# Three slots for left copies and sizes, an earlier completing row, and residual and bias laid into PSUM by ScalarE

## What was changed

`near` and `shift` get three slots in place of two, and the waits on the samples go back one step further. The row that completes `samp_dn` of the step before is issued first of the six copies, not last. The output sum leaves VectorE: ScalarE lays the input plus bias into `p_out` ("seed"), TensorE adds the convolution onto it (no matmul has the start flag), and ScalarE copies `p_out` out to `res` ("evacuate"). Both stand at the start of a ScalarE step. The output bias is computed on ScalarE too. SyncE's load waits for the seed, where it waited for the result.

```diff
-NX, NT, NU, NO = 6, 2, 3, 2
+NX, NT, NU, NO = 6, 3, 3, 2
...
-                hold(sp, "sp", out_done, n + AHEAD - NX + 1 + CREDIT)
+                hold(sp, "sp", seeded, n + AHEAD - NX + 1 + CREDIT)
...
+                if s != 0:
+                    sp.dma_start(samp_dn[P - C:P, z, G - 1], samp[0:C, a, 0]).then_inc(dn_last[z], 16)
                 sp.dma_start(samp_up[C:P, a], samp[0:P - C, a]).then_inc(moved[a], 16)
...
                 sp.dma_start(samp_dn[P - C:P, a, 0:G - 1], samp[0:C, a, 1:G]).then_inc(moved[a], 16)
-                if s != 0:
-                    sp.dma_start(samp_dn[P - C:P, z, G - 1], samp[0:C, a, 0]).then_inc(dn_last[z], 16)
...
-                act.wait_ge(samp_done, n - 1 + CREDIT)
+                act.wait_ge(samp_done, n - 2 + CREDIT)
                 nc.scalar.activation(near[:, t, :, :, 2:WP], ring[:, u % NX, :, :, 1:WP - 1], ACT.Copy)
...
+            def evacuate(b, i, u):
+
+                n = b * STEPS + i * U + u
+                act.wait_ge(out_mm, n + 1 + CREDIT)
+                act.wait_ge(stored[u % NO], (uses(b, i, u - 2, NO) + 1) * STORED)
+                nc.scalar.activation(res[:, u % NO], p_out[:, :, 0:W], ACT.Copy).then_inc(out_done, 1)
+
+            def seed(b, i, u):
+
+                act.wait_ge(out_done, b * STEPS + i * U + u + CREDIT)
+                nc.scalar.activation(p_out[:, :, 0:W], ring[:, u % NX, MID, :, 1:W + 1], ACT.Identity,
+                                     bias=bias[:, 2:3]).then_inc(seeded, 1)
...
+                if not (fresh and s <= LAG):
+                    evacuate(b, i, u - LAG - 1)
...
+                if not (fresh and s < LAG):
+                    seed(b, i, u - LAG)
+
+                act.wait_ge(samp_done, n - 2 + CREDIT)
                 for k in range(2):
...
-            def conv(dst, conv_no, above, below):
+            def conv(dst, conv_no, above, below, onto=False):
...
-                                                  src[:, g, dx:dx + W], start=(dx == 0), stop=(dx == KW - 1))
+                                                  src[:, g, dx:dx + W], start=(dx == 0 and not onto),
+                                                  stop=(dx == KW - 1), skip_group_check=onto)
...
-                pe.wait_ge(out_done, n + CREDIT)
-                conv(p_out, OUTC, samp_up[:, a], samp_dn[:, a]).then_inc(out_mm, 1)
+                pe.wait_ge(seeded, n + 1 + CREDIT)
+                conv(p_out, OUTC, samp_up[:, a], samp_dn[:, a], onto=True).then_inc(out_mm, 1)
...
-                nc.vector.scalar_tensor_tensor(res[:, u % NO], p_out[:, :, 0:W], bias[:, 2:3],
-                                               ring[:, u % NX, MID, :, 1:W + 1],
-                                               ALU.add, ALU.add).then_inc(out_done, 1)
```

More of the change, by code:

```diff
@@ L173, in conv_kernel @@
         out_done = sem("out_done")
+        out_live = sem("out_live")
+        seeded = sem("seeded")
         held = {"sp": sem("sp_held"), "dve": sem("dve_held")}
@@ L451, in offset_bias, with output_bias @@
                                          bias=raw_bias[:, k:k + 1], scale=0.5).then_inc(off_bias_set, 1)
+            def output_bias(images):
+                act.wait_ge(out_bias_mm, images)
+                nc.scalar.activation(bias[:, 2:3], p_stat[:, 4 + OUTC:5 + OUTC], ACT.Identity,
+                                     bias=raw_bias[:, 2:3], scale=-1.0).then_inc(out_bias_set, 1)
             def chunk_stats(images, q, slot, n_got):
@@ L476, in _ @@
             act.sem_inc(tanh_done[1], CREDIT)
+            act.sem_inc(out_done, CREDIT)
+            act.sem_inc(seeded, CREDIT)
             scale_offsets(1)
@@ L480, in _ @@
             offset_bias(1)
+            output_bias(1)
+            act.wait_ge(out_live, 1)
             lay_left(0, 0, 0, 0)
@@ L491, in step @@
                     stat_load(act, (b + 1) % B, q, u % NS)
+                if not (fresh and s <= LAG):
+                    evacuate(b, i, u - LAG - 1)
                 if s == LAG and not fresh:
-                    act.wait_ge(out_mm, n - LAG + CREDIT)
                     scale_output(b + 1)
-                act.wait_ge(samp_done, n - 1 + CREDIT)
+                    act.wait_ge(seeded, n - LAG + CREDIT)
+                    output_bias(b + 1)
+                if s == LAG:
+                    act.wait_ge(out_bias_set, b + 1)
+                if not (fresh and s < LAG):
+                    seed(b, i, u - LAG)
+                act.wait_ge(samp_done, n - 2 + CREDIT)
                 for k in range(2):
@@ L526, in _ @@
             images(act, step)
+            for late in range(U - LAG, U):
+                evacuate(B - 1, ITERS - 1, late - 1)
+                seed(B - 1, ITERS - 1, late)
+            evacuate(B - 1, ITERS - 1, U - 1)
         @block.tensor
@@ L592, in output @@
                 pe.wait_ge(dn_last[a], (uses(b, i, u, NU) + 1) * LAST)
-                pe.wait_ge(out_done, n + CREDIT)
-                conv(p_out, OUTC, samp_up[:, a], samp_dn[:, a]).then_inc(out_mm, 1)
+                pe.wait_ge(seeded, n + 1 + CREDIT)
+                conv(p_out, OUTC, samp_up[:, a], samp_dn[:, a], onto=True).then_inc(out_mm, 1)
             offset_means(1)
             output_mean(1)
+            pe.wait_ge(tiles_ready, 3)
+            conv(p_out, OUTC, samp_up[:, 0], samp_dn[:, 0]).then_inc(out_live, 1)
             def step(b, i, u, s, fresh):
@@ L608, in step @@
                     group_mean()
-                if s == LAG and not fresh:
-                    output_mean(b + 1)
                 if not (fresh and s < LAG):
                     output(b, i, u - LAG)
+                if s == LAG - 1 and not fresh:
+                    output_mean(b + 1)
                 if s == STEPS - 1:
@@ L666, in variance @@
                 nc.vector.tensor_copy(mean[:, 0:1], p_stat[:, 2:3]).then_inc(mean_ready, 1)
[L668 to L671, removed]
             partition_stats(1)
@@ L675, in _ @@
             variance(1, False)
-            output_bias(1)
             dve.sem_inc(samp_done, CREDIT)
@@ L757, in sample @@
                                         ALU.mult).then_inc(v_xprod, 1)
[L758 to L763, removed]
             def step(b, i, u, s, fresh):
@@ L779, in _ @@
             y_lerp(last, B - 1, ITERS - 1, U - 1)
-            for late in range(U - LAG, U):
-                result(B - 1, ITERS - 1, late)
 def kernel(x, L0_conv_w_off, L0_conv_b_off, L0_conv_w_dcn, L0_conv_b_dcn):
```

## The computation

```python
off = (sigmoid(conv2d(x, w_off, b_off)) - 0.5) * 2.0        # within -1..1 of a pixel
sampled = (v00 * (1 - wy) * (1 - wx) + v01 * (1 - wy) * wx
           + v10 * wy * (1 - wx) + v11 * wy * wx)
out = conv2d(sampled, w_dcn, b_dcn)

x = x + _L0_conv_ref(_gn(x), w_off, b_off, w_dcn, b_dcn)
```

## The kernel as it stood

| | |
|---|---|
| median of 3 runs | 5581.62 us (5576.2 to 5583.72) |
| profiled execution | 5596.5 us, span 5594.3 us |
| TensorE busy | 4797.4 us, 86% |
| VectorE busy | 4491.8 us, 80% |
| ScalarE busy | 3551.4 us, 63% |
| GpSimd busy | 1403.4 us, 25% |
| granted TensorE clock, mean | 0.948 |
| DMA | 1084.88 MB, mean 194 GB/s |

### One profiled run, no edit

How to read it: one execution, slowest core, us unless ns; L and a number is a source line. 1 busy time by engine, 2 the same in 40 slices (tenths; PEclk the granted TensorE clock), 3 DMA queues, 4 the chain that set the end, 5 groups by cost and what they waited for, 6 DMA issues and landing times.

```text
span 5594.3 us, 94838 instructions
## 1 busy us (share of the span) xinstructions
PE 4797.4 (86%) x27996; PEld 2179.8 (39%) x27996; DVE 4491.8 (80%) x3628; ACT 3551.4 (63%) x4638; POOL 1403.4 (25%) x491
## 2 busy tenths in 40 slices
PE   4888888888888888888888888888888888888887
PEld 2333443334433334333433334433343333433333
DVE  7777787878888788778887778888788778887777
ACT  6666656666576665666556665566656666566664
POOL 2222232222222222222222222222222222222222
PEclk9999999999999999999999999999999999999999
DMA  7888878887788877878778887788877888778886
GB/s 231 197 196 197 191 181 198 203 201 193 176 205 205 197 187 179 206 192 199 192 185 190 197 190 189 183 199 206 196 179 184 192 199 201 178 190 201 204 205 162
DMA packets 678175, 1084.88 MB, mean 194 GB/s; under 512 B 118208, under 2 KB 562592, under 8 KB 677792
## 3 DMA queue, kind: packets, MB, share of 16 engines
q1 hardware_dynamic: 636320, 929.92, 70.5%
q10 hardware_dynamic: 41472, 151.01, 9.3%
HBM read 625.91 MB, written 150.99 MB: 139 GB/s over the span
## 4 chain that ended last, share of the span: by engine, by line
PE 45%; issue 22%; SPq 10%; DVE 9%; DMA 7%; ACT 5%; DVEq 0%; ACTq 0%; POOL 0%
PE p_off L557 27%; PE p_out L557 18%; DMA samp_dn<-samp 7%; DVE near L742 3%; DVE samp L719 3%; ACT p_off L508 2%; ACT shift L503 2%; SPq L243 2%; DVE near L732 2%; SPq L290 1%; SPq L292 1%; SPq L291 1%; SPq L285 1%; SPq L284 1%; SPq L304 1%
## 5 line engine op out<-in xcount | busy, mean ns | idle before, releaser
L557 PE MATMUL p_off<-ring,wt 128*64 128x384 f32 x18432 | 3058.6, 487 | 31.1 <-issue 21.6
L557 PE MATMUL p_out<-samp_up,wt 128*64 128x384 f32 x4608 | 1800.0, 546 | 696.7 <-DMA samp_dn<-samp 468.5
L376 POOL TENSOR_TENSOR near<-ring,near 128x1544 f32<-128x1544 f32 x384 | 1340.0, 3489 | 4106.7 <-DVE near L756 4106.7
L557 PEld LDWEIGHTS p_off<-ring,wt 128*64 128x64 f32 x18432 | 1403.0, 137 | 1611.3 <-issue 1464.2
L732 DVE COPY_PREDICATED near<-p_off,ring 128x2292 f32<-128x2292 uint32 x384 | 1057.4, 2754 | 967.3 <-ACT p_off L508 967.0
L557 PE MATMUL p_out<-samp_dn,wt 128*64 128x384 f32 x4608 | 1803.3, 547 | 0.0
L432 ACT ACTIVATE near<-ring 128x2304 f32<-128x2304 f32 x385 | 820.3, 2131 | 998.6 <-DVE samp L719 997.5
L557 PEld LDWEIGHTS p_out<-samp_up,wt 128*64 128x64 f32 x4608 | 676.4, 153 | 1718.4 <-issue 1586.6
L503 ACT ACTIVATE shift<-p_off,bias 128x768 f32<-128x768 f32 x768 | 688.5, 897 | 888.1 <-PE p_off L557 883.9
L508 ACT ACTIVATE p_off<-p_off,bias 128x768 f32<-128x768 f32 x768 | 672.2, 875 | 24.9
L756 DVE TENSOR_TENSOR near<-shift,near 128x1544 f32<-128x1544 f32 x384 | 675.7, 1760 | 0.1
(11 more groups left out here) (47 smaller groups left out, 496.3 us busy)
## 6 DMA issues: line engine op xcount, KB each, us to landing
ring<-in_x SPq DMA_DIRECT2D x3079, 144.0 KB, 3.8
out<-res SPq DMA_DIRECT2D x1536, 96.0 KB, 3.1
stat_in<-in_x ACTq DMA_DIRECT2D x288, 512.0 KB, 4.9
samp_up<-samp SPq DMA_DIRECT2D x384, 289.5 KB, 3.9
samp_dn<-samp SPq DMA_DIRECT2D x384, 289.5 KB, 4.6
samp_up<-samp SPq DMA_DIRECT2D x760, 48.2 KB, 4.6
samp_dn<-samp SPq DMA_DIRECT2D x760, 48.2 KB, 4.7
ring<-in_x SPq DMA_DIRECT2D x36, 512.0 KB, 4.9
```

Source lines behind the costliest of these rows:

```text
L376: nc.gpsimd.tensor_tensor(pair, base, pair, ALU.add).then_inc(v_xlerp, 1)
L557: mm = nc.tensor.matmul(dst[half * HALF:(half + 1) * HALF, g, 0:W], wt[:, conv_no, dx, :], src[:, g, dx:dx + W], start=(dx == 0), stop=(dx ...
```

## On the chip

The kernel now needs 12.1% less time.

The changed kernel takes 4910.18 us (median of 4, 4901.63 to 4919.34) against 5582.67 us before (median of 4): ratio 0.8793, 95% interval 0.877 to 0.8817, so 12% less. Its profiled execution has a span of 4904.1 us.

What follows compares the result with a forecast made beforehand. The DMA was taken as the limit: 13.1 to 13.5 us in steps with statistics, 12.3 in others, mean 13.0; 384 x 13.0 is 4,990, plus about 100 for start and end, 5,090 us, range 4,870 to 5,340.

Steps and rivals of the forecast that it cites:

- its two waits: Left copy waiting for the sum of two steps back; TensorE standing 4.48 us for the lower samples before the output convolution.
- The loop through the left copy: Left copy 2.3, tanh and relu 1.8 and VectorE's instructions close a 13.0 us step; a third slot frees the left copy.
- VectorE's eight instructions: VectorE's share of the 13.0 us step, beside left copy 2.3 and tanh and relu 1.8 us.
- The wait for the row: TensorE stood 4.48 us before the output convolution; issuing the completing row five issues of 0.6 us sooner removes 3.2 us.
- The half-clock stretches: TensorE ran at half clock for some microseconds after its 4.48 us wait; most of this should go with the wait.
- What limits then: DMA transfers after the change: 13.1 to 13.5 us in steps with statistics, 12.3 in the others, 13.0 in the mean.
- The four steps: Steps of 14.3 us with DMA 91.6% busy, read as 13.1 us of transfer a step.
- The second estimate: If the DMA's busy time gives way, ScalarE's work per step limits the kernel, giving 4,850 us.
- ScalarE's bound: ScalarE with two added passes: 12.2 us in steps with statistics, 9.3 elsewhere, some 11.5 in the mean.
- the latter, about 0.8 us: VectorE loses the 1.0 us result sum, but its y difference then waits about 0.8 us for GpSimd's 3.5 us.
- The way to slower: ScalarE stands at a late output convolution's copy-out, delaying tanh and relu: 1.8 us more a step, 5,680 us; slower 0.05.

## Afterwards

### Why the prediction was right in its direction and its two waits, and wrong on the limit

The prediction was 5,090 us, 4,870 to 5,340, faster with 0.92. The kernel took 4,910: within the range, 180 us under the central value and 40 us above the lower end.

**The main cause.** Before the change TensorE was late for two reasons that the change takes away together. The left copy of a step had to wait for the samples of two steps back, which closes a loop of 13.0 us a step; and the output convolution had to wait for one row of the samples, 260 times in 384 steps, and after long waits TensorE ran at half clock. After the change TensorE waits 186 us before the output convolution in place of 697, needs 1,605 us for that convolution in place of 1,800, and 204 of 383 steps take no more than 11.8 us (the commonest 11.6, TensorE's own work). With three slots alone the kernel took 5159 us (ratio 0.931), with the earlier row alone 5160 us (0.929), with both and the output sum left on VectorE 4816 us (0.868): the two account for the whole gain, and 0.931 x 0.929 is 0.865. The third part, ScalarE laying residual and bias and copying the sum out, gives none of it; the whole change stands at 0.879, about 1.3% above the kernel without that part.

**The loop through the left copy** was predicted as 13.0 us a step and as the floor of the kernel before. Right: with the row moved first and two slots kept, 290 of 383 steps are 13.0 us. The prediction puts VectorE's eight instructions into it; in the timeline of before there are seven, from the predicated copy at 3005.82 us to the end of the samples at 3014.64, 8.8 us, which with 2.3 for the left copy and 1.8 for tanh and relu give the 13.0.

**The wait for the row** was predicted as 4.48 us, of which an issue five places earlier takes 3.2. Right in kind: putting the row last again cost the whole change 6% (0.9345 against 0.8793). But the place in the queue was not all. The copy of the row, which took 4.6 us to land in the kernel before (median), took 1.9 with the row moved first alone, and 2.5 with three slots alone, though it was still issued last. From the end of the samples to the landing of the row it was 8.0 us before, 2.1 with the earlier row alone, 5.9 with three slots alone and 3.3 in the whole change (medians). The trace of before shows what may lie on it: the left copy starts when the samples are done, and ScalarE issues the 512 KB load of the statistics at that very moment (at 3014.99 us), 0.2 us after SyncE has begun with the samples' copies (at 3014.80). In that kernel the row took 4.7 us to land in 261 steps with such a load issued in the 4.5 us before it, and 2.4 us in the other 115. With three slots the left copy no longer waits for the samples, and the load goes out earlier (at 1104.88 us in the changed kernel, the copies from 1108.68). That reading rests on the traces; no run moved the load alone. So three slots may act in two ways, through the loop and through the load, and only beside the earlier row, where the steps fell from 13.0 to 11.6 us, is it the loop that is seen to go.

**The half-clock stretches** were predicted to go with the wait. Right: one of the output convolution's matmuls took 546 ns in the mean before and 498 after, those of the offset convolutions 487 and 488, and the granted clock rose from 0.948 to 0.985. After the idle 4.48 us that ended at 3010.44 the matmuls had gone from 0.49 to 0.85 us for about 3 us; the two levels are 2.4 and 1.2 GHz. The Trainium skill, "TensorE: Matmul & The Clock Gate", section "HAM oscillation — how this bites in real kernels", says that pauses of TensorE in mid-kernel let its clock drop back, so that a wait for data costs more than itself. By that rule the trace agrees: 511 us less idle time brought 195 us of busy time with it.

**What limits then** was predicted to be the DMA, at 13.1 us of transfer in a step with statistics, taken from a busy share of 91.6% in four steps; with 12.3 us in the others it gave 13.0 us a step and 5,090 us. This is the step that failed. Measured are (4904 - 100) / 384 = 12.5 us a step, no more in the steps with statistics (12.5 in the mean) than in the others (12.6, the changes of images among them). Two things were wrong in it. The four steps were not a fair sample: over 27 such steps, from 2950 to 3350 us, the two main queues were busy 82.9%, 12.3 us a step, and over the whole span of before 4,464 us, 11.6 us a step. The prediction names that total and then reckons with 13.0 a step, 4,990 us, more than the DMA had been busy for the same bytes. And busy time was read as a fixed amount of work, which it is not: for the same bytes it fell from 4,464 to 4,119 us. With 10.6% of the bytes left out (three quarters of the stores) the time fell by 2.8% only, and nearly all of that by waits of TensorE for the samples' copies. The limit is TensorE, 36 pairs of matmuls at 0.32 us, 11.6 us a step and 4,454 us in all, busy 94% of the span, with steps of 13 to 17 us in between, where it waits for a copy or at the change of images. Close behind are VectorE with GpSimd and ScalarE, 11.5 us each in a full step, and SyncE, whose waits for the samples fell from 952 to 337 us. The second estimate, 4,850 us by "ScalarE's bound" if the DMA's busy time gives way, was 60 us off, but by luck: its own terms, 12.2 us in 288 steps, 9.3 in 96 and 100 for start and end, give some 4,510.

**ScalarE** was predicted at 12.2 us in steps with statistics. Its two new passes take 0.79 and 0.91 us, 1.7 together, not 1.8, and such a step of its work comes to 11.5 us (from the tanh at 1136.55 to that at 1148.31 us, less 0.27 idle), since successive instructions overlap a little. It fits under TensorE's 11.6, barely. What it costs is slack: VectorE's predicated copy waits 651 us for ScalarE's relu in the changed kernel and 198 us where the sum stayed on VectorE, with 4,133 against 3,510 us of work on ScalarE. VectorE had room for its 1.0 us: where it lacks that pass it waits for the relu, or, as in 53 steps of the changed kernel, for GpSimd's interpolation. The prediction had the latter, about 0.8 us, in every step; it is 44 us in all. Of the 86 us by which the span of the whole change is longer, TensorE shows 46 as idle time before the output convolution, 19 as waits for ScalarE's rescaled weights at the change of images, and 16 as busy time. That VectorE's later samples are behind the 46 is argued, not shown.

**The way to slower** named in the prediction was that ScalarE, in its fixed order, would put its new passes into the loop: 14.7 us a step, 5,680 us (384 x 14.7 is 5,645, and 5,745 with the 100 for start and end). It did not happen with three slots. With two slots and all the rest of the change it did: 14.6 us a step, and 5792 us, 4.5% above the kernel before. The parts of the change are thus not independent: the slots are worth 7% by themselves and make the difference between 0.879 and 1.045 beside the copy-out and the seed on ScalarE.

### What to carry to other kernels

Follow a loop over the slots before counting busy time: which instruction waits for which one of how many steps back, and what stands between them in the order of each engine; a third slot took 7% here with no engine's work changed. Issue first the small transfer that the bottleneck waits for, and look at what another queue issues at that same moment. Check a load per step, taken from a few steps, against the total over the span: here 13.0 us a step stood beside a total of 11.6. Work moved to an engine with idle time is not free if it stands between a wait and what the next engine needs: here the move of a 1.0 us pass cost 1.3% with three slots, and 12% with two (1.0445 against 0.9287).

### What the runs showed of the hardware

The busy time of the DMA is not a measure of its work. For the same bytes (1,085 MB) it was 4,464 us in the kernel before, 4,397 with the earlier row alone and 4,458 in the whole change with two slots, and between 4,090 and 4,119 us in the four kernels with three slots and all stores. In the first three the large load starts together with the samples' copies, in the four others some 2 to 4 us ahead of them.

The time in which a copy of 48 KB lands depends on what was issued around it: the same row took 4.6 us when it was issued last of six copies with the large load beside them, 2.4 to 2.5 us when issued last with the load well ahead, 1.9 us when issued first, together with the load, and 2.9 to 3.1 us when issued first some us behind the load, which itself takes about 5 us. That the load is the cause was not isolated.
